# Attention by turns of one transpose and one output, and a reordered opening, in a six-layer graph kernel

### What does this kernel compute?

```python
def _layernorm(x): ...
def directed(h, adj, Wl, bl, Ws, bs, Wr, br, g, beta):        # layers 1 to 3
    a = softmax(h @ h.T / sqrt(384))
    delta = a * adj
    attn = delta / (delta.sum(-1) + 1e-10)
    ctx = (attn * upper) @ (h @ Wl.T + bl) + diag(attn) * (h @ Ws.T + bs) + (attn * lower) @ (h @ Wr.T + br)
    return relu(normalized(ctx) * g + beta)
# layers 4 and 5: bilinear scores h @ (h @ W.T).T, masked by adj, exp, context, norm, relu
def attention(h, adj, Wq, bq, Wk, bk, Wv, bv, beta):          # layer 6, 12 heads of 32
    q, k, v = (split_heads(h @ W + b) for W, b in ((Wq, bq), (Wk, bk), (Wv, bv)))
    scores = q @ k.T / sqrt(32) + beta * adj
    probs = softmax(where(adj > 0, scores, -9e15))
    return merge_heads(probs @ v)
# x: (64, 128, 384); every kind adds its result to x after h = relu(layernorm(x))
```

### Which lines change?

Attention: TensorE issued a unit's 6 transposes and then the 6 outputs of the unit two before it; now one transpose and one output take turns, and the waits of the outputs stand ahead of the first transpose. Opening: ACT takes the high part of the transposed states (graphs 0 and 1) before the high part of the weights' chunks 0 and 1; the low part of the first chunk moves from GpSimd to VectorE, whose order changes around it; the high scores of graph 0 are formed before the first projection and those of graph 1 between its first two chunks, where both stood between the projections of graphs 2 and 3. No work is added or dropped.

```diff
--- before.py
+++ after.py
@@ -387,21 +387,27 @@
                         wait_weights(t, m)
                     for c in range(CHUNKS):
                         if n == 0:
+                            if c == 1:
+                                high_score(0, 1)
                             wait_first_chunk(c)
                         last = product(pe, w_bank[n % MATS][:, 0:FEATS], hT_of(t, c, g), [part[:, m, c, :] for part in w_of(t)],
                                        start=(c == 0), stop=(c == CHUNKS - 1))
                     last.then_inc(proj_in_psum, 1)
 
+            def high_score(t, g):
+                if t and g % 2 == 0:
+                    pe.wait_ge(conv_ready, nth(t - 1, 3 * (g // 2)))
+                pe.wait_ge(hT_ready, nth(t, g))
+                at = g % 2 * 2 * NODES
+                for c in range(CHUNKS):
+                    last = pe.matmul(square_bank[g // 2][:, at:at + 2 * NODES], hT[:, t % HALVES, c, 0, g, :],
+                                     hT[:, t % HALVES, c, :, g, :], start=(at == 0 and c == 0), stop=(c == CHUNKS - 1), skip_group_check=True)
+                if g % 2:
+                    last.then_inc(cross_in_psum, 1)
+
             def high_scores(t, pair):
-                if t:
-                    pe.wait_ge(conv_ready, nth(t - 1, 3 * pair))
-                for g in (2 * pair, 2 * pair + 1):
-                    pe.wait_ge(hT_ready, nth(t, g))
-                    at = g % 2 * 2 * NODES
-                    for c in range(CHUNKS):
-                        last = pe.matmul(square_bank[pair][:, at:at + 2 * NODES], hT[:, t % HALVES, c, 0, g, :],
-                                         hT[:, t % HALVES, c, :, g, :], start=(at == 0 and c == 0), stop=(c == CHUNKS - 1), skip_group_check=True)
-                last.then_inc(cross_in_psum, 1)
+                high_score(t, 2 * pair)
+                high_score(t, 2 * pair + 1)
 
             def add_cross(t):
                 for g in range(GROUP):
@@ -437,12 +443,12 @@
                 keep_clock(2)
                 transpose_h(0, 1)
                 keep_clock(1)
+                high_score(0, 0)
                 project(0, 0, matrices=(0,))
                 transpose_h(0, 2)
                 project(0, 1, matrices=(0,))
                 transpose_h(0, 3)
                 project(0, 2, matrices=(0,))
-                high_scores(0, 0)
                 project(0, 3, matrices=(0,))
                 high_scores(0, 1)
                 project(0, 0, matrices=(1,))
@@ -663,11 +669,11 @@
                         head_scores(v // SETS + 1)
                     for item in FILLS_AHEAD.get(v, ()):
                         fill(*item)
+                    if v in OUTPUTS_IN:
+                        begin_outputs(*OUTPUTS_IN[v])
                     for i in range(of_unit):
                         transpose_prob(v, i)
-                    if v in OUTPUTS_IN:
-                        begin_outputs(*OUTPUTS_IN[v])
-                        for i in range(of_unit):
+                        if v in OUTPUTS_IN:
                             output(*OUTPUTS_IN[v], i)
                     for item in FILLS_AFTER.get(v, ()):
                         fill(*item)
@@ -870,10 +876,10 @@
                 act.activation(w_parts[0][0][:, at], raw[:, at], ACT.Copy)\
                    .then_inc(first_high_done if c < CHUNKS - 1 else high_done, 1)
 
+            take_hT_high(0, 0)
             take_first_high(0)
-            take_hT_high(0, 0)
+            take_hT_high(0, 1)
             take_first_high(1)
-            take_hT_high(0, 1)
             take_first_high(2)
             take_hT_high(0, 2)
             take_hT_high(0, 3)
@@ -1326,13 +1332,14 @@
             first_norm(0)
             first_var(1)
             first_stats(2)
+            first_var(2)
             first_norm(1)
             take_hT_low(0, 0)
-            first_var(2)
+            split_first_low(0)
+            take_hT_low(0, 1)
+            first_norm(2)
             split_first_low(1)
-            take_hT_low(0, 1)
             split_first_low(2)
-            first_norm(2)
             first_stats(3)
             first_var(3)
             take_hT_low(0, 2)
@@ -1460,15 +1467,8 @@
                 pool.wait_ge(first_var_done, g + 1)
                 pool.tensor_tensor(pre_rstd[:, g:g + 1], pre_var[:, g:g + 1], minus_half[:, 0:1], ALU.pow).then_inc(first_rstd_done, 1)
 
-            def split_first_low(c):
-                at = first_chunk(c)
-                pool.wait_ge(first_high_done, c + 1)
-                pool.tensor_tensor(w_parts[0][1][:, at], raw[:, at], w_parts[0][0][:, at].bitcast(F32), ALU.subtract)\
-                    .then_inc(first_low_done[c], 1)
-
             first_rstd(0)
             first_rstd(1)
-            split_first_low(0)
             first_rstd(2)
             first_rstd(3)
```

### Where does the old version spend its time?

The page is one execution under the profiler, slowest core; times in us unless marked ns, Lnnn a source line. Parts: engine busy times, 40 slices in busy tenths (PEclk is TensorE's granted clock), DMA queues, the critical chain, the costliest instruction groups (busy, mean ns, idle before and its releaser), DMA issues.

```text
span 371.3 us, 6521 instructions; the slowest of 8 cores (370.1 to 371.3 us)
## 1 busy us (share of the span) xinstructions
PE 364.2 (98%) x2240; PEld 324.5 (87%) x2240; DVE 296.2 (80%) x974; ACT 163.7 (44%) x365; POOL 120.0 (32%) x203
## 2 busy tenths in 40 slices
PE   6999999999999999999999999999999999999996
PEld 5898898898898898897898888888888888889996
DVE  4889899999978778899679699698699976446663
ACT  2433344252260342354456314344317369567780
POOL 3200860763660852951860000000010263012121
PEclk9999999999999999999999999999999999999997
DMA  7998901000103002200020004100000000000101
GB/s 176 312 264 278 217 17 50 16 0 14 52 2 100 29 1 65 64 0 2 2 65 0 1 7 142 45 2 0 2 0 1 2 0 3 2 22 23 45 28 59
DMA packets 9616, 19.55 MB, mean 53 GB/s; under 512 B 1648, under 2 KB 6640, under 8 KB 9456
## 3 DMA queue, kind: packets, MB, share of 16 engines
q1 hardware_dynamic: 9584, 19.14, 18.0%
HBM read 17.57 MB, written 1.57 MB: 52 GB/s over the span
## 4 chain that ended last, share of the span: by engine, by line
PE 95%; DMA 2%; DVE 1%; SPq 0%; ACT 0%; issue 0%; DVEq 0%
PE bank L119 22%; PE bank L121 21%; PE bank L120 21%; PE bank L651 6%; PE bank L364 4%; PE bank L428 4%; PE bank L429 4%; PE bank L550 3%; PE bank L634 3%; PE bank L402 2%; PE bank L620 2%; DMA raw_weights<-in_weights 2%; PE bank L419 1%; PE bank L412 1%; PE bank L541 0%; DVE mixed L1125 0%
## 5 line engine op out<-in xcount | busy, mean ns | idle before, releaser
L119 PE MATMUL bank<-weights_high,hT 128*128 128x384 f32 x288 | 101.1, 351 | 0.9 <-POOL weights_low L1466 0.8
L121 PE MATMUL bank<-weights_high,hT 128*128 128x384 f32 x288 | 96.7, 336 | 0.0
L120 PE MATMUL bank<-weights_low,hT 128*128 128x384 f32 x288 | 96.4, 335 | 0.0
L119 PEld LDWEIGHTS bank<-weights_high,hT 128*128 128x128 f32 x288 | 54.2, 188 | 2.6 <-DVE hT L935 0.9
L120 PEld LDWEIGHTS bank<-weights_low,hT 128*128 128x128 f32 x288 | 54.2, 188 | 0.9
L121 PEld LDWEIGHTS bank<-weights_high,hT 128*128 128x128 f32 x288 | 54.0, 188 | 0.0
L955 DVE TENSOR_TENSOR proj<-bank,directed_bias 128x384 f32<-128x384 f32 x72 | 39.0, 552 | 10.6 <-PE bank L121 10.4
L119 PE MATMUL bank<-hT,weights_high 128*128 128x512 f32 x108 | 44.2, 409 | 0.0
L121 PE MATMUL bank<-hT,weights_low 128*128 128x512 f32 x108 | 42.2, 391 | 0.0
L120 PE MATMUL bank<-hT,weights_high 128*128 128x512 f32 x108 | 42.1, 389 | 0.0
L730 ACT ACTIVATE h<-h,shift,rstd 128x384 f32<-128x384 f32 x24 | 17.0, 707 | 47.1 <-POOL shift L1376 47.0
(11 more groups left out here) (127 smaller groups left out, 745.5 us busy)
## 6 DMA issues: line engine op xcount, KB each, us to landing
raw_weights<-in_weights SPq DMA_DIRECT2D x17, 576.0 KB, 5.7
out<-features SPq DMA_DIRECT2D x8, 192.0 KB, 1.9
directed_bias<-in_directed_bias SPq DMA_DIRECT2D x1, 1152.0 KB, 17.7
features<-in_x SPq DMA_DIRECT2D x4, 192.0 KB, 3.9
features<-in_x SPq DMA_DIRECT2D x1, 768.0 KB, 12.0
raw_weights<-in_weights SPq DMA_DIRECT2D x3, 192.0 KB, 6.2
directed_bias<-in_directed_bias SPq DMA_DIRECT2D x3, 192.0 KB, 8.2
directed_gamma<-in_directed_gamma SPq DMA_DIRECT2D x1, 576.0 KB, 9.7
```

The costliest lines, as they stand in the source:

```text
L119: pe.matmul(out, left[0], right[0], start=start, stop=False)
L120: pe.matmul(out, left[0], right[1], start=False, stop=False)
L121: return pe.matmul(out, left[1], right[0], start=False, stop=stop)
```

### How long did it take before?

| | |
|---|---|
| time, median of 3 runs | 374.35 us (373.17 to 375.61) |
| the profiled execution's own time | 373.04 us |
| its span | 371.3 us on the slowest core, 370.1 on the fastest |
| TensorE matmul busy | 364.2 us, 98% of the span |
| VectorE, ACT, GpSimd busy | 296.2, 163.7, 120.0 us |
| chain that ended last | TensorE 95%, DMA 2%, VectorE 1% |

### What did the forecast say?

TensorE's order, busy for 98% of the span, was taken as the bound. From 374.35 us the opening takes 0.5 (0.8 less 0.3), the attention nothing; rounded for turns hiding a little loading: 373.6 us, range 371.2 to 375.6.

### Faster or slower?

New time over old: 0.9896, so faster.

The changed kernel takes 369.98 us (median of 4 runs, 369.73 to 371.59) where the kernel before took 374.18 us beside it (median of 4). The ratio is 0.9896, with a 95% interval of 0.9866 to 0.9925: 2.8 to 5.0 us less. The forecast was 0.75 us less.

The account below looks back on a forecast made before the run.

Parts of the forecast that it names:

- TensorE's order bounds the kernel, and only what shortens its stream or an idle spell counts: Whole kernel: TensorE is busy for 98% of the span, so only a shorter stream or idle spell saves time.
- Both kinds load 128x128 weights at the same pace, so by turns they cost the same 2.0 us a unit: Attention: transposes (0.108 us each) and output passes (0.113) load alike, so 18 pieces by turns still cost 2.0 us.
- the chance that turns hide some loading: Attention: turns might hide a little loading; the sum was rounded down to 373.6 us for it.
- The reverse, loads hidden behind a longer stream, would give as much: Attention, rival: turns hide loads, gaining as much as 2.8 us; faster by over 1% had chance 0.09.
- the strongest way to the other side: Attention, rival: changes between transpose and product cost 2.8 us, giving 376.6 us; slower by over 1% had chance 0.07.
- A change of kind costs TensorE something, 376.6 us: Attention, rival: 0.02 us for each of 10 more changes in 14 units, 2.8 us; slower by over 1% 0.07.
- The second bank of transposes is full later, but its copy is in time: Attention: the bank fills 1.2 us later, but its copy (about 0.8 us) is needed only about a microsecond after.
- The earlier wait for an output bank costs 0.1 us once: Attention: the wait for a free output bank stands 0.65 us earlier, which could cost 0.1 us once.
- The opening gives 0.5 us that last to the end: Opening: 0.8 us of score matmuls run in waits, less 0.3 for later chunks; 0.5 us stays, TensorE then unbroken.
- The first product was expected at 9.1 to 9.5 us: Opening: the first projection product starts at about 9.1 to 9.5 us, hardly earlier than the 9.24 us before.

### Why was the prediction wrong, and where it held?

The main cause: in the attention, a unit (half of a graph's heads) has 6 transposes and 6 outputs of two passes each, and taking them by turns of one in place of one block after the other saves 0.23 us in each of 14 units, 3.2 us, of which 0.22 are given back in one wait. With this part of the change alone the kernel took 370.53 us against 373.59 (ratio 0.9917, interval 0.9896 to 0.9938); with the reordered opening alone it took 373.42 (0.9993, interval 0.9979 to 1.0007). The whole change made 0.9896 (0.9866 to 0.9925), and the two parts together account for it within these intervals.

- **"TensorE's order bounds the kernel, and only what shortens its stream or an idle spell counts": right.** It was busy for 98% of the span before and after, and its busy time fell with the span, 364.2 to 360.5 us.

- **"Both kinds load 128x128 weights at the same pace, so by turns they cost the same 2.0 us a unit": wrong, and this is the step that failed.** A unit fell from 2.01 to 1.78 us. The step took two equal distances for one limit, and gave the chance that turns hide some loading 0.25 us of the sum, where they gave 3.2. Six transposes in 0.65 us and twelve output passes in 1.35 us are 0.108 and 0.112 us a piece, but they aren't bound by the same thing. With only half of the weight columns loaded, transposes in blocks stayed 0.108 us apart, while output passes fell from 0.112 to 0.058 us. So an output pass in a block is paced by its load of 112 ns, and its stream of 33 columns, about 30 ns by the start of the pass behind it, lies hidden. A transpose is not paced by its load; its stream of 128 columns is the explanation that is left, with a load of some 62 ns hidden under the stream before it. By turns the transpose's long stream then runs over an output's long load, and the transpose's short load is what is left to pay behind the output's short stream: 62 + 112 + 112 = 286 ns a turn, where blocks pay 108 + 112 + 112 = 332. The trace after shows turns of 286 ns, but the 62 is worked out from that turn, so this is no test of it. The loads' own records, in the run with half of the columns, give 64 ns, and a kernel with turns of two transposes and two outputs bears out the saving for each hand-over from outputs back to transposes: a unit has five more of them by turns of one, 5 x 46 ns = 0.23 us, and two more by turns of two, which saved 0.09 us (1.88 us against 1.97). That an output bank changes with the kind is not the reason: transposes put into two banks by turns, in blocks, left a unit at 2.01 us.

  The trace of the kernel before held the answer. The 1.35 us of the twelve passes are not twelve equal steps: the second pass behind a block of transposes follows after 0.031 us, ten more after 0.112 each, and the head scores after 0.207. Where two units stand right behind each other, the first transpose behind outputs takes 0.144 us in place of 0.109. So a change to outputs saves 0.081 us and a change back costs 0.035, and five pairs of changes more make 5 x 0.046 = 0.23 us.

  The Trainium skill bears on this in "TensorE: Matmul & The Clock Gate", section "LDWEIGHTS (loading the stationary operand)": a load takes the number of weight columns divided by 1.2, in ns. An estimate by that rule is 107 ns for 128 columns and 53 for 64. The output passes agree, 112 and 58 ns. The transposes' loads don't, if the 62 ns that are worked out above hold; there the measurement decides. The same page, section "Back-to-back issue gap", says that the spacing in a stream is set by both the load and the matmul, pipelined. The trace agrees for blocks with full loads: 108 ns for a transpose, which its load doesn't set, and 112 for an output pass, which its load does.

- **"The reverse, loads hidden behind a longer stream, would give as much" as 2.8 us: the right mechanism, given too little weight.** It stood in one clause beside the strongest way to the other side, and faster by over 1% had a chance of 0.09. It gave 3.0 us: from the first unit with outputs to the last output pass TensorE took 44.69 us in place of 47.66.

- **"A change of kind costs TensorE something, 376.6 us": didn't happen.** Its 0.02 us a change came from no row. Only the change back to a transpose costs (0.035 us), the other saves more than that, and ten more changes in each of 14 units made the stream shorter.

- **"The second bank of transposes is full later, but its copy is in time": wrong by one wait.** The outputs had it in time, but VectorE copies that bank before its last reads of the head scores. The copy waited 0.17 us for the bank, and the projection that takes over the bank of the head scores started 0.33 us behind the last output pass, where it was 0.11 before: 0.22 us, once, on every core.

- **"The earlier wait for an output bank costs 0.1 us once": less than that.** One unit of the 14 starts 0.895 us behind its head scores and not 0.881.

- **"The opening gives 0.5 us that last to the end": not shown.** With the opening alone the kernel gained 0.3 us, by an interval of 0.8 us less to 0.3 more. The first product was expected at 9.1 to 9.5 us; by the cores' medians it came at 8.80 us in the changed kernel and at 9.12 with the opening alone, against 9.11 before. The gain was to come from score matmuls that run in TensorE's waits. They were priced at 0.8 us, where by the starts (15.64 to 16.35 us before) six cost 0.71; three of them now stand ahead of the first product, and the product with the weights' second chunk comes 0.5 us later than before and not up to 0.3. From the first product to the projections with the second matrix are 8.99 us in place of 9.16, so some 0.2 us were hidden. Nor was TensorE busy without a break from there on each core: on one, VectorE waited 1.25 us for the second half's states to land, the masked scores came late, and TensorE took 28.53 us from the sum of this step's scores to the same point of the next, in place of 27.57. And the metric takes the slowest core, while with the opening alone the first product started anywhere from 8.71 to 10.16 us on the eight cores, latest on one where TensorE ran at half pace (products 0.32 us apart in place of 0.17), a scatter larger than the gain.

### What carries over to other kernels?

Equal distances between starts don't say that two kinds of matmul have the same limit: here 0.108 us was not the load and 0.112 us was. Look at the columns of each (33 moving columns against 128 loaded ones), halve the load in a trial, and above all read the single starts where one kind hands over to the other: in this kernel they gave the saving, 0.081 - 0.035 us, before anything was changed. Where a block that its load doesn't pace stands next to one that its load does, taking them by turns of one is worth a trial: here it gave 46 ns for each hand-over, without any work less. Then look for the engine that is now late: one projection had to wait 0.22 us for VectorE. A gain of half a microsecond at the start of a kernel can't be told from none by the slowest core of eight when a late transfer or some microseconds at half clock cost as much: in six of the seven profiled executions of this case the slowest core was one with such a stretch of lower clock, at its start or at its end.

### What did the runs show of the hardware that was not expected?

- A float32 transpose's load of a 128x128 operand comes out at about 62 ns (worked out from the turn) or 64 (from the loads with half of the columns), and the load of the same shape for each pass of a float32 product at 110 to 112 ns. The duration of a load's record is not that cost: the same transposes' loads are recorded with 0.14 us in blocks and 0.22 to 0.23 by turns.
- Within a turn the single starts aren't regular: output 0.144 us after the transpose, its second pass 0.031 us later, the next transpose 0.112 us after that. The sum of a turn is what the account by loads and streams explains; why the starts lie just so was not tested.
- With 64 loaded columns in place of 128, the first output of a block followed the last transpose after 0.202 us in place of 0.109. This stays open.
